# The last pair's rotated queries added by GpSimd, second scores bank by bank, and rotation tables in a transfer of their own

### Which function is being tuned?

```python
x = x + tanh(g_xattn[0]) * attention0(layernorm(x), ctx)     # 16 heads of 16, causal, rotary, 4 key groups
x = x + tanh(g_ffn[0])   * bitlinear_ffn(layernorm(x))       # hidden 1024, weights rounded to -1, 0, 1
x = x + tanh(g_xattn[1]) * latent_attention(layernorm(x), ctx)
x = x + tanh(g_ffn[1])   * experts(layernorm(x))             # 64 experts, top 8, one shared

# in latent_attention, 16 heads:
q_big = einsum('bshk,hkq->bshq', q_hk, w_kc_q)               # 192 wide for each head
q_big = q_big * cos_q + rotate_half(q_big) * sin_q           # the rotation
q_r = einsum('bshq,hqr->bhsr', q_big, W_qr)
scores = einsum('bhsr,bhlr->bhsl', q_r, k_r)
```

### What was edited?

GpSimd adds the products of all eight pairs, and the tables of order are new. In the first attention each matmul of the scores reports by itself, the second set waits bank by bank instead of for the whole first set, the fill-in matmul between the two sets is left out, and the copies of the first two folded weights both go to VectorE, behind its first copy of transposed probabilities. The gates and rotation tables (51 KB) become an input of their own, `rope_in`, issued on ScalarE's queue behind the keys and ahead of the identity; the queries' weights (131 KB) stay on SP's queue. The diff, without the declarations and the host's side of the new input:

```diff
@@ -75,7 +75,8 @@
 PARAMS = (("b1", HID), ("b2", D))
 KEYS_IN = (("ctx", KT * DC), ("kw", DC))
 ROPE = (("cos0", HD), ("sin0", HD), ("cos0k", KT * HD), ("sin0k", KT * HD))
-QUERIES_IN = (("g", 4), ("qw", D), *ROPE)
+ROPE_IN = (("g", 4), *ROPE)
+QUERIES_IN = (("qw", D),)
 CONSTS = (("ident", P), ("causal", T), ("cosk", KT * DC), ("sink", KT * DC), ("cosq", FCH * P), ("sinq", FCH * P))
 CONSTS_EARLY = P + T
 CONSTS_KEYS = CONSTS_EARLY + 2 * KT * DC
...
@@ -146,33 +147,33 @@
 
 
 
-PE_LATENT = (("heads", 0), ("heads", 1), ("spread", 0), ("heads", 2), ("queries", 0), ("queries", 1), ("rest_queries", 0),
-             ("rest_queries", 1), ("fold", 13), ("heads", 3), ("fold", 14), ("queries", 2), ("rest_queries", 2),
-             ("reduced", 0), ("rest_reduced", 0), ("heads", 4), ("queries", 3), ("rest_reduced", 1), ("scores", 0),
-             ("rest_queries", 3), ("reduced", 1), ("queries", 4), ("heads", 5), ("reduced", 2), ("scores", 1),
-             ("rest_queries", 4), ("rest_reduced", 2), ("heads", 6), ("reduced", 3), ("fold", 15), ("scores", 2),
-             ("rest_reduced", 3), ("turned", 0), ("queries", 5), ("rest_queries", 5), ("values", 0), ("reduced", 4),
-             ("scores", 3), ("rest_reduced", 4), ("turned", 1), ("queries", 6), ("rest_queries", 6), ("heads", 7),
-             ("scores", 4), ("rest_reduced", 5), ("turned", 2), ("queries", 7), ("rest_queries", 7), ("reduced", 5),
-             ("values", 1), ("scores", 5), ("output", 0), ("output", 1), ("turned", 3), ("rest_reduced", 6), ("reduced", 6),
-             ("reduced", 7), ("values", 2), ("scores", 6), ("rest_reduced", 7), ("turned", 4), ("scores", 7), ("values", 3),
-             ("turned", 5), ("output", 2), ("values", 4), ("output", 3), ("turned", 6), ("output", 4), ("values", 5),
-             ("turned", 7), ("output", 5), ("values", 6), ("values", 7), ("output", 6), ("output", 7))
-ACT_LATENT = (("heads", 0), ("heads", 1), ("heads", 2), ("fold", 13), ("heads", 3), ("fold", 14), ("reduced", 0),
-              ("heads", 4), ("reduced", 1), ("scores", 0), ("split", 0), ("heads", 5), ("split", 1), ("split", 2),
-              ("reduced", 2), ("scores", 1), ("heads", 6), ("split", 3), ("fold", 15), ("split", 4), ("reduced", 3),
-              ("scores", 2), ("split", 5), ("values", 0), ("split", 6), ("split", 7), ("reduced", 4), ("scores", 3),
-              ("split", 8), ("split", 9), ("heads", 7), ("scores", 4), ("reduced", 5), ("values", 1), ("scores", 5),
-              ("reduced", 6), ("values", 2), ("reduced", 7), ("scores", 6), ("values", 3), ("scores", 7), ("values", 4),
-              ("values", 5), ("values", 6), ("values", 7))
-POOL_LATENT = (("queries", 0), ("queries", 1), ("queries", 2), ("queries", 3), ("scaled", 0), ("low", 0), ("queries", 4),
-               ("scaled", 1), ("low", 1), ("low", 2), ("scaled", 2), ("queries", 5), ("low", 3), ("scaled", 3),
-               ("queries", 6), ("scaled", 4), ("low", 4), ("low", 5), ("scaled", 5), ("low", 6), ("scaled", 6), ("low", 7),
-               ("scaled", 7), ("low", 8), ("low", 9))
+PE_LATENT = (("heads", 0), ("heads", 1), ("spread", 0), ("queries", 0), ("queries", 1), ("rest_queries", 0),
+             ("rest_queries", 1), ("heads", 2), ("fold", 13), ("fold", 14), ("heads", 3), ("rest_reduced", 0),
+             ("queries", 2), ("queries", 3), ("reduced", 0), ("rest_queries", 2), ("rest_queries", 3), ("scores", 0),
+             ("rest_reduced", 1), ("heads", 4), ("reduced", 1), ("fold", 15), ("queries", 4), ("heads", 5),
+             ("rest_reduced", 2), ("scores", 1), ("reduced", 2), ("rest_queries", 4), ("heads", 6), ("rest_reduced", 3),
+             ("reduced", 3), ("scores", 2), ("turned", 0), ("queries", 5), ("rest_queries", 5), ("values", 0),
+             ("reduced", 4), ("scores", 3), ("turned", 1), ("rest_reduced", 4), ("queries", 6), ("rest_queries", 6),
+             ("heads", 7), ("scores", 4), ("turned", 2), ("queries", 7), ("rest_reduced", 5), ("rest_queries", 7),
+             ("reduced", 5), ("values", 1), ("scores", 5), ("reduced", 6), ("values", 2), ("rest_reduced", 6), ("output", 0),
+             ("turned", 3), ("output", 1), ("rest_reduced", 7), ("scores", 6), ("reduced", 7), ("turned", 4), ("values", 3),
+             ("scores", 7), ("values", 4), ("turned", 5), ("output", 2), ("output", 3), ("turned", 6), ("output", 4),
+             ("values", 5), ("turned", 7), ("output", 5), ("values", 6), ("values", 7), ("output", 6), ("output", 7))
+ACT_LATENT = (("heads", 0), ("heads", 1), ("heads", 2), ("fold", 13), ("fold", 14), ("heads", 3), ("split", 0), ("split", 1),
+              ("reduced", 0), ("heads", 4), ("scores", 0), ("reduced", 1), ("fold", 15), ("split", 2), ("split", 3),
+              ("heads", 5), ("reduced", 2), ("scores", 1), ("heads", 6), ("reduced", 3), ("split", 4), ("split", 5),
+              ("scores", 2), ("values", 0), ("split", 6), ("split", 7), ("reduced", 4), ("scores", 3), ("split", 8),
+              ("heads", 7), ("split", 9), ("scores", 4), ("reduced", 5), ("values", 1), ("reduced", 6), ("scores", 5),
+              ("values", 2), ("reduced", 7), ("scores", 6), ("values", 3), ("scores", 7), ("values", 4), ("values", 5),
+              ("values", 6), ("values", 7))
+POOL_LATENT = (("queries", 0), ("queries", 1), ("low", 0), ("low", 1), ("queries", 2), ("queries", 3), ("scaled", 0),
+               ("low", 2), ("low", 3), ("queries", 4), ("scaled", 1), ("low", 4), ("queries", 5), ("scaled", 2), ("low", 5),
+               ("queries", 6), ("scaled", 3), ("scaled", 4), ("low", 6), ("queries", 7), ("scaled", 5), ("low", 7),
+               ("low", 8), ("scaled", 6), ("low", 9), ("scaled", 7))
 DVE_LATENT = (("queries", 0), ("queries", 1), ("queries", 2), ("scores", 0), ("queries", 3), ("sums", 0), ("scores", 1),
               ("queries", 4), ("sums", 1), ("scores", 2), ("turned", 0), ("queries", 5), ("sums", 2), ("scores", 3),
               ("turned", 1), ("queries", 6), ("sums", 3), ("scores", 4), ("turned", 2), ("sums", 4), ("queries", 7),
-              ("scores", 5), ("turned", 3), ("sums", 5), ("scores", 6), ("turned", 4), ("scores", 7), ("sums", 6),
+              ("scores", 5), ("turned", 3), ("sums", 5), ("scores", 6), ("turned", 4), ("sums", 6), ("scores", 7),
               ("turned", 5), ("sums", 7), ("turned", 6), ("turned", 7))
 
...
@@ -190,11 +191,11 @@
 POINTS = list(FOLDED)
 
 FOLD_BANK = (7, 6, 7, 3, 4, 5, 7, 2, 6, 3, 7, 0, 3, 0, 1, 4)
-FOLD_BY_DVE = (0, 12)
+FOLD_BY_DVE = (0, 1, 12)
 
 TURNED_BANK = (4, 5, 0, 1)
 
-WARM = {"start": 18, "scores": 1, "norm": 0, "gelu": 3, "y": 0, "router": 3}
+WARM = {"start": 18, "norm": 0, "gelu": 3, "y": 0, "router": 3}
 
 
 def folds_before(point):
...
@@ -539,7 +541,7 @@
             grouped = lambda a: a[:].rearrange("p i (g d) -> p i g d", d=HD)
             g.wait_ge(kin_in, 16)
             own(nc.gpsimd.tensor_tensor(kn[:], ctx_sb, kw, ALU.mult))
-            g.wait_ge(qin_in, 16)
+            g.wait_ge(rin_in, 16)
             nc.gpsimd.tensor_tensor(grouped(kr), grouped(kn), by_group(c0k), ALU.mult)
             for lo, other in ((0, hw), (hw, 0)):
                 last = nc.gpsimd.tensor_tensor(grouped(ktmp)[:, :, :, lo:lo + hw], grouped(kn)[:, :, :, other:other + hw],
...
@@ -635,10 +637,8 @@
 
 
             def add_turned(p):
-                if p < HP - 1:
-                    g.wait_ge(lq_turned, p + 1)
-                    nc.gpsimd.tensor_tensor(own_cos[p % 2][:], own_cos[p % 2][:], partner_sin[p % 2][:], ALU.add
-                                            ).then_inc(roped, 1)
+                g.wait_ge(lq_turned, p + 1)
+                nc.gpsimd.tensor_tensor(own_cos[p % 2][:], own_cos[p % 2][:], partner_sin[p % 2][:], ALU.add).then_inc(roped, 1)
 
             def scale_probs(p):
                 g.wait_ge(linv_ready, p + 1)
...
@@ -693,6 +693,7 @@
         def _(act):
             own = OwnSteps(act, act_own)
             act.dma_start(kin[:], keys_in).then_inc(kin_in, 16)
+            act.dma_start(rin[:], rope_in).then_inc(rin_in, 16)
             act.dma_start(c_sb[:, 0:P], consts[:, 0:P]).then_inc(ident_in, 16)
             act.wait_ge(ones_ready, 2)
             warm(ACT.Sqrt)
@@ -700,7 +701,7 @@
             nc.scalar.activation(rk[:, 0:1], rkr[:, 0:1], ACT.Sqrt).then_inc(a_root, 1)
             act.wait_ge(k_var, 1)
             nc.scalar.activation(rk[:, 1:], rkr[:, 1:], ACT.Sqrt).then_inc(k_root, 1)
-            act.wait_ge(qin_in, 16)
+            act.wait_ge(rin_in, 16)
             nc.scalar.activation(tg[:], param("g"), ACT.Tanh).then_inc(tg_ready, 1)
 
             def copy_fold(n):
...
@@ -747,8 +748,6 @@
             for s in range(SETS + 1):
                 if s < SETS:
                     exps(s)
-                if s == 0:
-                    copy_folds("scores")
                 if s == SETS:
                     absolutes(0)
                 if s >= 1:
...
@@ -973,14 +972,17 @@
                 if s == 0:
```

(46 more changed lines are left out.)

### What does the profiler show before the change?

The page is one execution under the profiler, slowest core; times in us unless marked ns, Lnnn a source line. Parts: engine busy times, 40 slices in busy tenths (PEclk is TensorE's granted clock), DMA queues, the critical chain, the costliest instruction groups (busy, mean ns, idle before and its releaser), DMA issues.

```text
span 128.5 us, 2606 instructions; the slowest of 8 cores (125.5 to 128.5 us)
## 1 busy us (share of the span) xinstructions
PE 116.9 (91%) x880; PEld 84.7 (66%) x880; DVE 86.5 (67%) x203; ACT 76.8 (60%) x191; POOL 53.9 (42%) x96
## 2 busy tenths in 40 slices
PE   5959898999789999999946999899999999999991
PEld 2335476655669776777733677478688888888880
DVE  0957977769753977889894534366398788688421
ACT  4436999897951418997404340366496877776330
POOL 5570999969130353999993389030000000000000
PEclk9999999999999999999997579999999999999999
DMA  4899999999999999999999997200000000000001
GB/s 116 171 313 291 317 351 309 305 335 321 317 343 321 324 332 314 319 328 335 316 335 350 338 329 272 90 0 3 5 3 0 0 0 5 0 0 0 0 0 41
DMA packets 6492, 25.21 MB, mean 196 GB/s; under 512 B 720, under 2 KB 1616, under 8 KB 6224
## 3 DMA queue, kind: packets, MB, share of 16 engines
q1 hardware_dynamic: 6192, 24.89, 59.9%
q10 hardware_dynamic: 288, 0.16, 0.5%
HBM read 24.92 MB, written 0.13 MB: 195 GB/s over the span
## 4 chain that ended last, share of the span: by engine, by line
PE 72%; DVE 15%; DMA 3%; ACT 2%; issue 2%; POOL 2%; SPq 0%; DVEq 0%; POOLq 0%; ACTq 0%
PE pair_bank L1284 18%; PE pair_bank L1309 11%; PE pair_bank L1132 5%; PE pair_bank L1202 3%; DMA qin<-queries_in 3%; PE pair_bank L1009 3%; PE pair_bank L1298 3%; PE pair_bank L1214 3%; PE pair_bank L902 3%; PE pair_bank L1229 3%; PE pair_bank L1238 2%; DVE own_cos L1518 2%; PE pair_bank L893 2%; PE pair_bank L1149 2%; PE pair_bank L982 2%
## 5 line engine op out<-in xcount | busy, mean ns | idle before, releaser
L1576 DVE TENSOR_TENSOR act_u<-silu,pair_bank 128x256 f32<-128x256 f32 x16 | 6.7, 421 | 9.0 <-ACT silu L861 8.2
L861 ACT ACTIVATE silu<-pair_bank,rstd 128x256 f32<-128x256 f32 (+1 forms) x17 | 7.8, 463 | 6.9 <-PE pair_bank L1284 6.8
L800 ACT ACTIVATE probs_all<-pair_bank,lneg 128x256 f32<-128x256 f32 x16 | 7.5, 473 | 6.3 <-DVE lneg L1522 6.3
L640 POOL TENSOR_TENSOR own_cos<-own_cos,partner_sin 128x384 f32<-128x384 f32 x7 | 7.0, 1004 | 9.5 <-DVE partner_sin L1514 9.5
L647 POOL TENSOR_SCALAR probs_all<-probs_all,linv 128x256 f32<-128x256 f32 x16 | 7.5, 482 | 5.0 <-DVE linv L1528 5.0
L1132 PE MATMUL pair_bank<-hT,query_raw 128*128 128x128 f32 x64 | 8.6, 279 | 0.6 <-ACT hT L789 0.6
L871 ACT COPY actT<-pair_bank 128x256 f32<-128x256 f32 x16 | 6.0, 373 | 4.6 <-PE pair_bank L1298 3.6
L1534 DVE COPY probsT_all<-pair_bank 128x512 f32<-128x512 f32 x8 | 5.5, 689 | 4.7 <-PE pair_bank L1214 4.7
L953 PE MATMUL pair_bank<-filler 128*128 128x512 bf16 x25 | 7.4, 444 | 1.3 <-POOL filler L525 1.3
L1132 PEld LDWEIGHTS pair_bank<-hT,query_raw 128*128 128x128 f32 x64 | 7.7, 192 | 1.4 <-issue 1.4
L427 POOL TENSOR_TENSOR own_low<-own_quads,w_high 128x256 fp32r<-128x256 f32 x12 | 8.4, 729 | 0.0
(11 more groups left out here) (248 smaller groups left out, 330.3 us busy)
## 6 DMA issues: line engine op xcount, KB each, us to landing
fold_raw<-experts SPq DMA_DIRECT2D x6, 768.0 KB, 23.9
fold_raw<-fold_w SPq DMA_DIRECT2D x8, 512.0 KB, 16.7
query_raw<-query_w SPq DMA_DIRECT2D x8, 448.0 KB, 19.6
own_quads<-experts SPq DMA_DIRECT2D x4, 768.0 KB, 20.7
query_raw<-experts SPq DMA_DIRECT2D x4, 768.0 KB, 24.4
w_raw<-w SPq DMA_DIRECT2D x2, 1024.0 KB, 11.6
w_raw<-experts SPq DMA_DIRECT2D x2, 768.0 KB, 23.1
par<-params SPq DMA_DIRECT2D x1, 640.0 KB, 16.6
```

The lines of the kernel that those rows point to most:

```text
L640: nc.gpsimd.tensor_tensor(own_cos[p % 2][:], own_cos[p % 2][:], partner_sin[p % 2][:], ALU.add).then_inc(roped, 1)
L800: last = nc.scalar.activation(probs[p % 4][:, j], pair_bank[scores_pair(p)][:, j, 0:T], ACT.Exp, bias=lneg[:, h:h + 1], accum_out=lsum[:, ...
L861: nc.scalar.activation(silu[n % 2][:, 0:w], bank[n % 4][:, 0:w], ACT.Silu, scale=rstd[:]).then_inc(silu_done, 1)
```

### How long did it take before?

| | before |
|---|---|
| time, median of 3 runs | 130.26 us (130.18 to 130.31) |
| profiled execution: its own time | 130.31 us |
| its span, slowest core (all cores) | 128.5 us (125.5 to 128.5) |
| busy share PE, DVE, ACT, POOL | 91%, 67%, 60%, 42% |
| PE busy on core 0, 37 to 64 us | 26.76 of 27 us |
| PE busy on core 0, 64 to 70 us | 3.14 of 6 us |
| granted clock on core 0: 64 to 68, 68 to 70, 70 to 74, 74 to 76, 76 to 78 us | 1.00, 0.73, 0.50, 0.57, 1.00 |
| granted clock on core 1, 64 to 78 us | 1.00 |
| input of queries: 178 KB, issue to landing | 3.8 us |

### Faster or slower?

Run time went down by 3.3%.

| | before | after |
|---|---|---|
| time, median (4 runs each, same session) | 130.28 us | 125.94 us |
| spans of the profiled execution, all cores | 125.5 to 128.5 us | 122.8 to 124.6 us |
| mean granted clock of the cores | 0.973 to 0.999 | 0.998 to 1.000 |

The ratio is 0.9669, with a 95% interval of 0.9637 to 0.9700: 4.3 us, or 3.3%, faster.

A forecast was written before the change was run, and what follows sets the result against it. The prediction took TensorE's wait for the last pair's addition, and the half-speed clock behind it, as the limit: 130.3 us minus about 3 (about 1 for the addition, about 2 for the clock) gave 127.4 us, range 125.6 to 129.9.

The forecast's parts named there:

- Both terms of the sum: Latent attention's last pair: about 1 us from the earlier addition, and about 2 us from a rarer half-speed stretch.
- the addition is done 0.7 to 1.5 us sooner, worth about 1 us: Last pair's addition of rotated queries, moved to GpSimd: done 0.7 to 1.5 us sooner, a gain of about 1 us.
- the held exponentials: Last pair: exponentials behind VectorE were held up as well by its 3.03 us addition; no size of their own given.
- the clock is worth up to 3 us on the slowest core, counted as 2: Behind TensorE's wait for the last addition: shorter idling makes half speed rarer, up to 3 us, counted about 2.
- nothing for the first attention and the transfers: First attention's scores about 0.5 us sooner, tables a few tenths: counted nothing, as VectorE already waited 0.95 us for GpSimd's sums.
- The way to the other side: Pairs 2 to 7: GpSimd late, TensorE waits 1 to 2 us at several, clock falls earlier; about 131.5 us; slower 0.11.

The follow-up runs named there:

- the first part alone: Kernel before with only the first attention bank by bank, copies moved, fill-in matmul left out and tables transferred separately; old orders, last addition on VectorE: 130.15 us, ratio 0.9984.
- the latent part alone: Kernel before with GpSimd's last addition and all four new tables of order of the latent attention; first attention and transfers as before: 125.15 us, ratio 0.9627.

### Why was the prediction right, and where terms were off?

**The main cause.** The last pair's addition sat on VectorE with both inputs in SBUF, beside a row of GpSimd instructions that read SBUF too, and was kept out until that row was over: 3.03 us for an instruction that takes 0.56 us, and the same on all eight cores (3.01 to 3.04 us). With the addition left on VectorE and only GpSimd's splits made to wait for it, the kernel took 125.15 us (ratio 0.9618), all of the gain. Moving the addition to GpSimd does the same in another way: 125.3 us with that move alone. VectorE's multiplications and maxima of the same stage, which have at most one input in SBUF, took 0.56 and 0.69 us with GpSimd idle or busy. The Trainium skill, page "SBUF — State Buffer", section "SBUF: two separate sides", states that a VectorE instruction with two SBUF inputs and a GpSimd instruction that reads SBUF share an exclusive port, held for a whole instruction. The traces agree that they exclude each other. For how long they differ from the page, and the measurement decides: the hold was not one instruction of 0.73 us but the whole row, as VectorE's addition outlasted four splits in a row in the kernel before and two in the kernel with the addition put back, by 0.41 and 0.42 us.

**Direction and size of the whole.** The prediction was 127.4 us, in a range of 125.6 to 129.9 us; measured were 125.94 us, near its lower end. The direction held, the gain was forecast as about 3 us (130.3 minus 3 us would be 127.3 us) and was 4.3 us. Both terms of the sum were too small: on core 0 they came to 2.1 and 2.8 us, 4.9 us together. The kernel gained less than that because the time is that of the slowest core, and in the profile after the change this was a core that began the latent attention 1.2 us later than core 0 had done before. Three kernels that freed VectorE and left the first attention as it was gained 5.0 to 5.1 us.

**Step: the addition is done 0.7 to 1.5 us sooner, worth about 1 us.** The first half just held: measured from the first matmul of the heads, with which the latent attention starts, it was done 0.7 us sooner. The second half was mis-sized. The latent attention became 2.1 us shorter at full clock (41.94 to 39.81 us), because what mattered was not when the addition ended but that it held VectorE's queue: the maxima behind it now start at 64.78 us and not at 67.61 us, ScalarE's idle time of 4.92 us for them is gone, and TensorE's second idle time of 1.05 us with it. Two kernels point to slack behind the end of the addition: with it moved to GpSimd in the old orders and in the new ones, it was done 28.3 and 29.6 us after the first matmul of the heads, and both took the same time (125.3 and 125.15 us). How much of this slack the new orders made is open. The prediction named the held exponentials and then priced only the addition.

**Step: the clock is worth up to 3 us on the slowest core, counted as 2.** The mechanism held and the term was at the upper end of its "up to 3". With TensorE's wait filled by matmuls that nothing reads, and the 3.03 us addition left as it was, the kernel took 127.39 us: 2.9 us for the clock alone. In the kernel before, on core 0, TensorE was busy for 0.37 us in 66 to 68 us and for 0.95 us in 68 to 70 us, and the granted clock was 0.73 in the second of these stretches and 0.50 from 70 us on. In the changed kernel the idle time there is 0.59 us, and all cores stay at 0.998 or above. Why cores 1 and 7 kept the full clock before, with the same idle times, no run shows. The Trainium skill, page "TensorE: Matmul & The Clock Gate", section "The HAM clock gate (the "warmup" mystery)", has two levels, 1.2 and 2.4 GHz, and a return to the lower one after idling; the granted clocks of 0.50 and 1.00 agree.

**Step: nothing for the first attention and the transfers.** It held in the kernel as it was: with the first attention bank by bank and the separate transfer of the tables, but the old orders and the last addition on VectorE, the ratio was 0.9984 (0.9953 to 1.0014). Beside the latent part it is open (below). What sets the end of that stage on core 0 is when the weights land: from the start of GpSimd's first step on them to the update of the residual it is 11.76 us before and 11.79 us after, whatever the attention does meanwhile. VectorE's wait for the sums grew from 0.95 to 1.28 us.

**The way to the other side.** It was feared that the splits moved ahead would make GpSimd late and TensorE wait at several pairs, for about 131.5 us. They did not: with the last addition on GpSimd the attention takes 39.80 to 39.85 us with the old orders and 39.79 to 39.83 us with the new ones, and in the changed kernel TensorE's only idle time over 0.5 us within the attention is that of 0.56 to 0.59 us before the last pair's reduced queries.

**What stays open.** The addition and the new orders without the first attention's part had a median of 125.15 us, and the whole change 125.94 us, in different sessions. All four executions of the whole change were slower than those of the three kernels that freed VectorE and left the first attention as it was (125.78 to 126.43 against 124.79 to 125.56 us, and one of 139.7 us), so a cost of 0.6 to 0.8 us of the first part is possible. In the whole change's profile the weights landed later than in that of the kernel without the first part (GpSimd starts on them at 12.94 against 12.20 us, median of the cores). But the kernel before had 12.85 us in the session of the whole change, and the first part alone, with the same transfers, had 12.20 us in a later one, so this can't be put down to the change. The whole change and the latent part alone were not timed side by side.

### What carries over to other kernels?

Before an element-wise instruction with two SBUF inputs is given to VectorE, look at what GpSimd runs at that time: a duration several times that of its like can be a wait in disguise (3.03 us here, against 0.56 us). Moving it to GpSimd, or letting GpSimd wait for it, were equally good cures here (125.3 and 125.15 us). Price a late instruction by everything that stands behind it in its engine's queue, and not by its own result alone. And where TensorE idles, look at the granted clock of the microseconds that follow, on all cores: here the clock cost 2.9 us, more than the 2.1 us that the held queue cost at full clock.

### What did the runs show of the hardware that was not expected?

GpSimd's splits are four instructions of 0.73 us each, and VectorE's addition did not get in between any two of them, nor between the two of the row in the changed kernel with the addition put back on VectorE. It ended 0.41 to 0.42 us after the row's last instruction, on every core of both kernels, and took 0.56 us where GpSimd ran nothing.

In the changed kernel the identity goes out third on ScalarE's queue, behind the 50 KB of tables. These are two of the transfers of core 7 in its first 12 us; the last column is us from issue to landing:

```profile
c_sb<-consts ACTq DMA_DIRECT2D x1, 64.0 KB, 7.6
rin<-rope_in ACTq DMA_DIRECT2D x1, 50.0 KB, 4.6
```

The identity took 7.6 us, against 4.6 us on the same core of the kernel before. This core is the worst: over all cores it took 4.6 to 7.6 us after and 3.2 to 4.6 us before (medians 6.2 and 4.2 us), so its later place cost the identity about 2 us. TensorE's transposes waited 1.37 us for it on core 7. The first scores began at 10.52 us on this core, 9.49 us before. Since the weights landed late there too (GpSimd started on them at 14.13 us), no run shows that this wait cost anything in the end.
